# Second attention scores contracted over 128 rows instead of 80, and first scores made for two units in a row

## The edit

QC and KP get all 128 partitions. Rows 80 to 127 are zero in both, written once before the turns: QC by a memset, KP by the copies that also write rows 64 to 79. Second scores now contract over the 128 rows. In every even step of a turn PE makes the first scores of two units and then the second scores of the first of them; in the odd step it makes the second scores of the other.

```diff
-            QC = attention.enter_context(nc.sbuf_tensor("QC", [ROWS_K, PW, GROUPS, D], F32R))
-            KP = attention.enter_context(nc.sbuf_tensor("KP", [ROWS_K, PW, HPT, D], F32R))
+            QC = attention.enter_context(nc.sbuf_tensor("QC", [P, PW, GROUPS, D], F32R))
+            KP = attention.enter_context(nc.sbuf_tensor("KP", [P, PW, HPT, D], F32R))
...
+            nc.vector.memset(QC[MAXR:P].bitcast(F32), 0.0).then_inc(q_zero, 1)
             ln1_stats(Turn(0), 2)
...
             def put_max(T, d, h):
 
+                if T.tile(d) == 0 and not h:
+                    act.wait_ge(q_zero, 1)
...
             def select(s):
-                of = SELC[MAXR:ROWS_K, :]
-                return (KP[MAXR:ROWS_K, s].rearrange("r (p g) d -> r p g d", p=2),
+                of = SELC[MAXR:P, :]
+                return (KP[MAXR:P, s].rearrange("r (p g) d -> r p g d", p=2),
...
-            def step(T, u):
-                s0, s1 = T.slot(0), T.slot(-1)
+            def first_scores(T, u):
+                s0 = T.slot(0)
                 if T.has(0):
...
+            def second_scores(T, u):
+                s1 = T.slot(-1)
                 if T.has(-1):
                     if u == 0 and T.b == 1:
                         pe.wait_ge(k_zero, 2)
+                        pe.wait_ge(q_zero, 1)
...
             def turn(T):
                 for u in range(UNITS):
-                    step(T, u)
+                    if u % 2 == 0:
+                        first_scores(T, u)
+                        first_scores(T, u + 1)
+                    second_scores(T, u)
                     if u == 0 and T.has(-2):
                         sums(T, -2, 3)
```

More of the change, by code:

```diff
@@ L257, in build @@
         k_zero = sem("k_zero")
+        q_zero = sem("q_zero")
         k_select = sem("k_select")
@@ L829, in _, with select @@
                 q_low(Turn(0), n)
+            def select(s):
+                of = SELC[MAXR:P, :]
+                return (KP[MAXR:P, s].rearrange("r (p g) d -> r p g d", p=2),
+                        bass.AP(of.tensor, of.offset, [list(of.ap[0]), [0, 2], [1, GROUPS], [0, D]]))
+            nc.vector.memset(QC[MAXR:P].bitcast(F32), 0.0).then_inc(q_zero, 1)
             ln1_stats(Turn(0), 2)
-            def select(s):
-                of = SELC[MAXR:ROWS_K, :]
-                return (KP[MAXR:ROWS_K, s].rearrange("r (p g) d -> r p g d", p=2),
-                        bass.AP(of.tensor, of.offset, [list(of.ap[0]), [0, 2], [1, GROUPS], [0, D]]))
             dve.wait_ge(pool_const, 17)
```

## The computation

```python
def xattn(q, k, v):                      # q = layernorm(x), k = v = ctx
    qh = q.reshape(b * h, d // h, m)     # (256, 8, 256)
    kh = k.reshape(b * h, d // h, -1)
    vh = v.reshape(b * h, c // h, -1)
    qk = einsum('bdm,bdn->bmn', qh, kh) * scale
    return einsum('bmn,bcn->bcm', softmax(qk, axis=-1), vh).reshape(b, c, m)

def ffn(x):                              # softmax router, top 8 of 64
    for w_gu, w_d, c in experts:         # c: weight of each token, mostly 0
        gate, up = split(x @ w_gu.T, 2)
        acc += c[:, None] * (silu(gate) * up @ w_d.T)

x = x + tanh(g_xattn) * xattn(layernorm(x), ctx, ctx)
x = x + tanh(g_ffn) * ffn(layernorm(x))
```

## Where the time went without the edit

| | |
|---|---|
| Median of 3 runs | 799.39 us |
| The profiled execution's own time | 791.97 us |
| Its span in the profile | 790.1 us |
| Its mean granted TensorE clock | 0.823 |
| Busy: PE, PEld, DVE, ACT, POOL | 563.4, 433.7, 534.3, 420.1, 370.1 us |
| DMA traffic | 160.88 MB, mean 204 GB/s |
| First and last start of the second scores (L1245) | 51.5 and 405.1 us |

### One profiled run, no edit

The page is one execution under the profiler, slowest core; times in us unless marked ns, Lnnn a source line. Parts: engine busy times, 40 slices in busy tenths (PEclk is TensorE's granted clock), DMA queues, the critical chain, the costliest instruction groups (busy, mean ns, idle before and its releaser), DMA issues.

```text
span 790.1 us, 13641 instructions
## 1 busy us (share of the span) xinstructions
PE 563.4 (71%) x4004; PEld 433.7 (55%) x4004; DVE 534.3 (68%) x1424; ACT 420.1 (53%) x869; POOL 370.1 (47%) x416
## 2 busy tenths in 40 slices
PE   0346999499699999998971039989898989992000
PEld 0233666266466666665631039988898888881000
DVE  1723558367489858578578767877777777771897
ACT  5123547255477757467540027978787777881000
POOL 8410222064356625344356714766776776674000
PEclk9999999655799858579575559999999999997555
DMA  5999879899858955648122355887878787834886
GB/s 109 231 248 214 222 215 242 181 259 228 203 125 169 211 139 122 153 127 262 61 68 97 109 164 186 286 267 260 260 258 276 260 265 254 280 124 146 329 304 233
DMA packets 68881, 160.88 MB, mean 204 GB/s; under 512 B 12441, under 2 KB 32943, under 8 KB 66784
## 3 DMA queue, kind: packets, MB, share of 16 engines
q1 hardware_dynamic: 47024, 98.75, 44.2%
q0 software_dynamic: 19632, 59.43, 25.0%
q10 hardware_dynamic: 2176, 2.10, 0.8%
HBM read 90.34 MB, written 74.07 MB: 208 GB/s over the span
## 4 chain that ended last, share of the span: by engine, by line
PE 40%; DMA 26%; SPq 10%; issue 8%; DVE 8%; ACT 5%; POOL 3%; POOLq 0%; ACTq 0%; DVEq 0%
DMA X<-x_rows 15%; PE ST L1245 11%; PE OX L1262 10%; PE SC L1231 6%; SPq L428 4%; DVE OT L1020 4%; DMA ACC<-y_rows 4%; DMA k_scr<-KS 4%; PE SC L1394 3%; POOL x_rows L626 3%; DMA KP<-k_scr 2%; PE ST L1380 2%; SPq L418 2%; ACT PE_T L1176 2%; PE ST L1406 2%
## 5 line engine op out<-in xcount | busy, mean ns | idle before, releaser
L730 DVE TENSOR_REDUCE MX<-SC 128x4 f32<-128x1024 f32 x128 | 155.1, 1219 | 106.5 <-PE SC L1231 106.3
L1082 ACT ACTIVATE PE_T<-ST 128x512 f32<-128x512 f32 x256 | 139.2, 597 | 162.7 <-PE ST L1245 161.8
L670 POOL DMA_INDIRECT y_rows<-PE_T,IDXE x128 | 127.5, 996 | 86.2 <-ACT PE_T L1176 36.3
L626 POOL DMA_INDIRECT x_rows<-XN,IDX x128 | 125.1, 977 | 77.0 <-DVE IDX L787 41.7
L1245 PE MATMUL ST<-QC,KP 80*128 80x256 f32 x512 | 130.8, 385 | 10.1 <-ACT PE_T L1082 9.9
L1231 PE MATMUL SC<-KP,QC 32*128 32x256 f32 x512 | 82.4, 411 | 60.6 <-DVE ROWS L842 27.2
L1394 PE MATMUL SC<-XTP,WP 128*128 128x320 f32 x768 | 124.7, 312 | 0.0
L1245 PEld LDWEIGHTS ST<-QC,KP 80*128 80x128 f32 x512 | 94.8, 253 | 40.2 <-issue 25.9
L1394 PEld LDWEIGHTS SC<-XTP,WP 128*128 128x128 f32 x768 | 114.6, 190 | 0.2 <-issue 0.2
L1231 PEld LDWEIGHTS SC<-KP,QC 32*128 32x128 f32 x512 | 51.1, 245 | 104.1 <-issue 91.3
L1262 PE MATMUL OX<-PE_T,V 128*32 128x256 f32 x1024 | 96.7, 512 | 0.0
(11 more groups left out here) (134 smaller groups left out, 815.4 us busy)
## 6 DMA issues: line engine op xcount, KB each, us to landing
W<-experts_dram SPq DMA_DIRECT2D x64, 384.0 KB, 6.6
x_rows<-FILL POOLq DMA_DIRECT2D x40, 576.0 KB, 8.4
XE<-x_rows SPq DMA_DIRECT2D x64, 288.0 KB, 6.8
ACC<-y_rows SPq DMA_DIRECT2D x16, 1024.0 KB, 7.3
QC<-q_scr SPq DMA_DIRECT2D x64, 128.0 KB, 5.7
X<-x_rows SPq DMA_DIRECT2D x32, 144.0 KB
k_scr<-KS SPq DMA_DIRECT2D x16, 256.0 KB, 6.2
q_scr<-QS SPq DMA_DIRECT2D x16, 256.0 KB, 3.3
```

The source lines that it names most:

```text
L626: pool.indirect_dma_start(x_rows, bass.IndirectOffsetOnAxis(ap=IDX[:, rows, k:k + 1], axis=0), XN2[:, rows, :], None).then_inc(dispatched[ ...
L670: pool.indirect_dma_start(y_rows, bass.IndirectOffsetOnAxis(ap=IDXE[:, n % YS, j:j + 1], axis=0), Y[:, n % YS, j, :], None, bounds_check=T ...
L730: nc.vector.tensor_reduce(MX[:, u // 4].rearrange("p r (j g) -> p j r g", j=2)[:, :, :, group(u) % 4], SC[:, u % 2, :, :].rearrange("p j ( ...
L1082: nc.scalar.activation(PE_T[:, h % EXP_RING, :], ST[:, j, :], ACT.Exp, scale=SCALE).then_inc(exp_done, 1)
```

## Timing with the edit

The kernel now needs 3.7% less time.

The changed kernel takes 762.59 us (median of 10 runs, 760.86 to 768.65) against 795.63 us for the kernel before beside it (median of 10, 787.7 to 807.64). The ratio is 0.9633, 95% interval [0.9584, 0.9682]. A ratio here leaves out executions more than 1.5% above the fastest of the same kernel. The profiled execution took 763.24 us, its span is 761.5 us, and its mean granted clock 0.863 where it was 0.823.

The account below looks back on a forecast made before the run. The prediction took TensorE, often at half clock, to bound the attention stage, with VectorE sharing the limit at full clock. It summed 799 - 26 (clock) + 5 (pairing) = 778 us, then predicted 776 us, range 740 to 806.

Parts of the forecast that it names:

- the fuller array holds the clock: Attention stage: second scores contracting 128 rows in place of 80 hold the clock for longer, not always.
- it costs no time: Second scores over 128 rows stream the same 256 columns and load the same 128, so no cost in time was expected.
- half of 52 us: Attention stage, 140 to 395 us: full clock throughout would give back about 52 us; half, 26 us, was counted.
- the prediction's own rate of 1 - 25/40: The same product runs 25 times in 20 us at half clock and 40 at full; applied to 140 us at 1.2 GHz.
- transfers take part of it: Transfers were taken to eat part of the clock's gain, one reason for counting 26 of 52 us.
- the pairing costs 5 us: Pairing asks for the previous unit's maximum earlier: 0.5 us a turn lost at full clock over some ten turns.
- the way to slower: Clock heeds none of this, added waits stay or drop it sooner: 811 us; slower by over 1% given 0.22.

## Looking back

### Why the prediction was right, and which term was small

**The cause.** The second scores over 128 rows keep TensorE's clock at 2.4 GHz for more of the attention stage, and that is the whole gain. With the 128 rows alone, in the old order of work, the kernel took 759.03 us against 797.16 us on the same chip, ratio 0.9521 [0.9475, 0.9566]; the changed kernel beside it took 766.49 us. With the pairing alone it took 794.52 us in that comparison and 785.31 against 793.56 us in another.

**That the fuller array holds the clock, as I took it: right, and shown from 80 rows to 128.** In one order of work, with only the contracted rows changed, the mean granted clock from 220 to 300 us was 0.75 over 80 rows (0.65 in a second profile), 0.91 over 96, and 0.96 over 128 (0.91 in a second profile), though the added rows hold zeros. The Trainium skill, "TensorE: Matmul & The Clock Gate", section "What's actually happening", puts the clock down to how busy the engine has been recently. By the records here that is too coarse: in the kernel before TensorE was busy 20.00 of 20.00 us from 320 to 340 us at 0.50, and in the changed kernel 17.74 us at 0.97.

**That it costs no time: right.** Four second scores take 0.74 us at full clock over 80 rows and over 128, and 1.22 us at half clock over either.

**The size of the gain, half of 52 us: the step that was too small.** The 52 us came from some 140 us at 1.2 GHz after 140 us, at 25 second scores in place of 40 in 20 us, and I halved it for transfers and a partial effect. The 128 rows alone gave 797.16 - 759.03 = 38 us, and 793.56 - 758.89 = 35 us in another comparison. Where they gave it can be read from a pair of transposes that TensorE makes once for each of the 16 tiles. Here are the sixth and the last, first of the kernel before and then of the one with the 128 rows alone.

```profile
227.05 0.44 PE L1334 MATMUL ST<-IDENT,N 128*128 128x128 f32 x2
...
412.53 0.44 PE L1334 MATMUL ST<-IDENT,N 128*128 128x128 f32 x2 [0.46 <-ACT XT L1128]
```

```profile
222.99 0.44 PE L1342 MATMUL ST<-IDENT,N 128*128 128x128 f32 x2
...
380.76 0.44 PE L1342 MATMUL ST<-IDENT,N 128*128 128x128 f32 x2 [0.46 <-ACT XT L1132]
```

At the sixth pair the 128 rows are 4.1 us ahead, at the last 31.8 us. So the half was an average of two stretches that have little in common. By its clock columns, taken as a mix of the two levels, the kernel before has some 60 us at 1.2 GHz between 140 and 220 us and some 81 us between 220 and 400 us. At the prediction's own rate of 1 - 25/40 these would be worth 23 and 30 us, an estimate. The first part gave 4.1 us at most, the second 27.7 us, nearly all of its 30.

I also left out the part before 140 us, where the clock's record says 1.00. That was no harm, but by luck: the record is wrong there. It stands beside 112 and 116 matmuls in 20 us, the pace of the half-clock stretches (115), and until 118 us the second scores of the kernel before have the length that they have at 1.2 GHz. These are its rows, and then one of the changed kernel.

```profile
85.44 1.22 PE L1245 MATMUL ST<-QC,KP 80*128 80x256 f32 x4
...
119.07 0.74 PE L1245 MATMUL ST<-QC,KP 80*128 80x256 f32 x4
```

```profile
85.97 0.74 PE L1253 MATMUL ST<-QC,KP 128*128 128x256 f32 x4
```

The changed kernel was at full clock by 86 us and gained nothing by it: it then stood idle for 9.79 us ahead of the first scores at 128.71 us, and made the third pair of transposes at 146.72 us, where the kernel before made it at 141.24 us.

**That transfers take part of it: right.** TensorE's longest idle times are ahead of first scores, where the profile names no releaser ("issue") while the DMA engines are busy: 16.9 us in the kernel before between 60 and 400 us, 36.7 us after. From 180 to 200 us of the changed kernel TensorE is busy 7.42 us at a DMA share of 0.98. A faster TensorE reaches the end of what is loaded sooner. In all eight profiles, over 80, 96 or 128 rows and in either order, the sixth pair of transposes falls between 216.07 and 227.05 us, and only the ten pairs behind it differ: they take 185.5 us in the kernel before, 191.9 and 192.4 us with the pairing alone, 168.4 us over 96 rows paired, 163.5 and 170.9 us in the changed kernel, 157.8 and 161.9 us with the 128 rows alone. That it is the loads of keys and queries that end these waits is read from the order of the work and was not tried by itself.

**That the pairing costs 5 us: right in sign, and nearly in size, in part by luck.** It costs 7.5 us. I had put 0.5 us on a turn at full clock; in a turn that stays at full clock it is 17.23 - 16.79 = 0.44 us. TensorE's waits for VectorE's maxima are 22.4 us in all in the run with both parts and none with the 128 rows alone, while waits on ScalarE's exponentials fell from 14.6 to 4.9 us. But in one profile of the changed kernel seven turns in a row last some 18.8 us, and in each of them the clock falls after the long wait. This is the way to slower that the prediction named as its strongest rival, seen here inside a gain: added waits, and a clock that falls sooner. In that same profile the sixth pair of transposes came 7 us sooner than with the 128 rows alone, which takes half of this back. How the 7.5 us divide between the waits and the clock stays open.

The forecast of 776 us lay 13 us over the measured 762.59 us. Some 4 us of that is the start: the sum begins at 799 us, the median of three runs, and ten runs gave 795.63 us. Most of the rest is the gain of the clock, 35 to 38 us in place of 26, and 7.5 in place of 5 us for the pairing goes the other way. The sum gives 778 us, and the step from there to 776 has no working, nor has the 811 us of the way to slower.

### What to carry to other kernels

When a busy TensorE runs at half clock, look at how much of the array its matmuls fill. Padding a contraction with rows of zeros cost no time here and gave back 4.8% of the whole kernel. Test such a change by itself: the reordering that came with it took back a fifth of the gain, because at full clock VectorE is nearly the limit (18.24 of 20 us) and a buffer that is asked for one step sooner becomes a wait. And look at where the kernel waits for transfers before counting on the clock: up to about 225 us a faster TensorE brought 4 us here, behind that 28 us.

### What the runs showed of the hardware that I had not expected

- Sixteen rows of zeros are enough to be seen: from 80 to 96 contracted rows the clock from 220 to 300 us rose from 0.75 to 0.91 between two profiles, and on one chip the slowest of four executions over 96 rows (770.87 us) was faster than the fastest of six over 80 (776.98 us). Whether other values than zeros in these rows would do more was not tried.
- The record of the granted clock can stand at 1.00 while the engine runs at half of it. Up to 118 us in the kernel before, the lengths of the matmuls (1.22 us for four second scores against 0.74) give it away. The mean clock of a whole execution has this stretch in it and is too high by it.
- Eight first scores of 32 rows in a row take 0.67 us until the next product starts (257.24 to 257.91 us), where four take 0.43 us (254.69 to 255.12 us in the kernel before). So the pairing does shorten them, by 0.19 us for each pair at full clock, and still loses more than that in waits.
